# A depthwise convolution mix on eight cores: the order of every engine made anew, own rows permuted in DRAM, a bias added by ScalarE

**Trace summary.** The page is one execution under the profiler, slowest core; times in us unless marked ns, Lnnn a source line. Parts: engine busy times, 40 slices in busy tenths (PEclk is TensorE's granted clock), DMA queues, the critical chain, the costliest instruction groups (busy, mean ns, idle before and its releaser), DMA issues.

```text
span 95.0 us, 1284 instructions; the slowest of 8 cores (92.5 to 95.0 us)
## 1 busy us (share of the span) xinstructions
PE 73.9 (78%) x432; PEld 69.2 (73%) x432; DVE 52.6 (55%) x102; ACT 29.2 (31%) x63; POOL 39.6 (42%) x61
## 2 busy tenths in 40 slices
PE   5998688989997729596619999999992009999960
PEld 5996678979975638495519997899990009999950
DVE  3932655765598504502486101579999698004891
ACT  5960471544379561604311122294000000000000
POOL 7802033598439980000054000029999998000000
PEclk9999999999999996559995559999999975589998
DMA  1978899999999987000063000081384214200131
GB/s 42 265 160 148 297 303 306 301 314 307 297 324 355 292 180 290 38 0 0 0 175 95 0 0 0 0 215 51 86 235 158 108 66 158 110 0 0 55 110 55
DMA packets 4998, 14.00 MB, mean 147 GB/s; under 512 B 896, under 2 KB 1536, under 8 KB 4736
## 3 DMA queue, kind: packets, MB, share of 16 engines
q1 hardware_dynamic: 4272, 12.75, 46.2%
q10 hardware_dynamic: 720, 1.18, 3.4%
HBM read 11.83 MB, written 2.10 MB: 147 GB/s over the span
## 4 chain that ended last, share of the span: by engine, by line
PE 44%; DVE 21%; POOL 11%; DMA 7%; issue 7%; ACT 4%; SPq 2%; POOLq 0%; DVEq 0%; ACTq 0%
PE ps L1006 31%; PE ps L886 9%; DMA rows<-x_rows_dram 7%; DVE x_own L811 6%; POOL x_own L605 5%; POOL x_own L596 5%; DVE bn L634 3%; DVE bands L700 3%; DVE xn L669 3%; SPq L361 2%; DVE dev L655 2%; ACT xT L335 2%; DVE xT L335 1%; ACT junk L436 1%; PE ps L896 1%
## 5 line engine op out<-in xcount | busy, mean ns | idle before, releaser
L1006 PE MATMUL ps<-bands,xT 128*128 128x192 f32 x256 | 53.3, 361 | 7.6 <-DVE x_own L811 6.7
L1006 PEld LDWEIGHTS ps<-bands,xT 128*128 128x128 f32 x256 | 47.2, 213 | 8.1 <-issue 7.0
L886 PE MATMUL ps<-pack_a_sb,xn 128*128 128x128 f32 x72 | 12.3, 306 | 5.9 <-ACT xT L335 4.0
L596 POOL TENSOR_TENSOR x_own<-x_own,bmix 128x512 f32<-128x512 f32 (+2 forms) x10 | 10.7, 1088 | 11.9 <-DVE bmix L800 11.9
L886 PEld LDWEIGHTS ps<-pack_a_sb,xn 128*128 128x128 f32 x72 | 9.6, 157 | 8.1 <-issue 6.2
L811 DVE SCALAR_TENSOR_TENSOR x_own<-ps,wt,x_own 128x512 f32<-128x512 f32 (+2 forms) x18 | 10.1, 572 | 7.9 <-PE ps L1006 6.5
L453 ACT COPY y_own<-ps 128x384 f32<-128x384 f32 x16 | 7.6, 475 | 19.5 <-PE ps L1006 19.5
L335 DVE COPY xT<-ps 128x512 f32<-128x512 f32 x8 | 5.5, 690 | 14.4 <-PE ps L886 14.4
L811 DVE SCALAR_TENSOR_TENSOR mix<-y_own,wt,mix 128x512 f32<-128x512 f32 x8 | 11.4, 1457 | 0.1
L634 DVE BATCH_NORM_STATS2 bn<-rows 128x6 f32<-128x512 f32 x12 | 7.9, 681 | 1.1 <-DMA rows<-x_rows_dram 1.1
L335 ACT COPY xT<-ps 128x512 f32<-128x512 f32 (+1 forms) x12 | 6.2, 513 | 7.0 <-PE ps L886 6.9
(11 more groups left out here) (75 smaller groups left out, 51.9 us busy)
## 6 DMA issues: line engine op xcount, KB each, us to landing
rows<-x_rows_dram SPq DMA_DIRECT2D x7, 512.0 KB, 9.7
bands<-bands_dram SPq DMA_DIRECT2D x16, 168.0 KB, 3.5
bands<-bands_dram SPq DMA_DIRECT2D x16, 132.0 KB, 4.4
x_own<-x_tiles_dram SPq DMA_DIRECT2D x2, 1024.0 KB, 8.1
out_dram<-x_own ACTq DMA_DIRECT2D x4, 256.0 KB, 2.1
out_dram<-x_own SPq DMA_DIRECT2D x3, 256.0 KB, 2.0
rows<-x_rows_dram SPq DMA_DIRECT2D x2, 256.0 KB, 3.3
pack_g_sb<-pack_g_dram SPq DMA_DIRECT2D x1, 333.5 KB, 11.4
```

Of the source, the lines that this page charges most:

```text
L596: nc.gpsimd.tensor_tensor(x, x, bmix[:, 2 * first:2 * (first + n)].unsqueeze(2).broadcast_to((P, 2 * n, SPX)), ALU.add).then_inc(biased, 1)
L886: last = nc.tensor.matmul(ps[:, bank, n * P:(n + 1) * P], xn[:, group, at:at + WIN], ident[:, :], start=True, stop=True, is_transpose=True)
L1006: ins = nc.tensor.matmul(out[:, half, :, :, :], xT[:, c, 2 * BC * role:2 * BC * role + P], rhs, start=(role == 0), stop=(role == 1))
```

**Starting point.**

| | before |
|---|---|
| time, median of 3 runs (lowest to highest) | 96.18 us (96.0 to 96.53) |
| the profiled execution's own time | 96.79 us |
| its span, the slowest core (all cores) | 95.0 us (92.5 to 95.0) |
| PE busy | 73.9 us (78%) |
| DVE busy | 52.6 us (55%) |
| POOL busy | 39.6 us (42%) |
| ACT busy | 29.2 us (31%) |
| mean granted TensorE clock, core 0 | 0.888 |
| moved by DMA | 14.00 MB |

**Computes.**

```python
x3, x5, x7 = (dwconv(gn(x), w, b, pad) for w, b, pad in ((w3, b3, 1), (w5, b5, 2), (w7, b7, 3)))
x_out = einsum('bchw,oc->bohw', concat([x3, x5, x7], 1), w_pw) + b_pw
g = mean(x_out, (2, 3))
logits = mish(g @ w_a1.T + b_a1) @ w_a2.T + b_a2
weights = softmax(logits, 1)                                  # (32, 3)
out = x + einsum('bk,bkchw->bchw', weights, stack([x3, x5, x7], 1))
# x: (32, 128, 32, 32) f32; gn: group norm, 32 groups of 4 channels
```

**Change tried.** The list of every engine is put in another order. In the convolution group 3 is turned at pairs 13 to 15, around the logits, which stand at pair 14 and no longer at pair 16; the statistics of rows 1 to 7 and the gate's matmuls stand earlier. 18 warm-up matmuls become 13, of which 5 wait for row 0's halves. Row 5's statistics go from ScalarE to VectorE. For units 0 to 3 ScalarE weighs branch 0 and adds the bias, VectorE adds branches 1 and 2 to x_own and then the weighed tile, and GpSimd adds nothing there. The own rows lie in DRAM in the order that the transposes want, so that the normalisation reads and writes contiguously. Row 1 is loaded ahead of the first bands, the third bands ahead of rows 6 and 7, and the stores of units 0 to 3 are issued by SyncE.

```diff
-ACT_ROWS = (4, 5)
+ACT_ROWS = (4,)
...
+        zeroings = (2, 1, 1)
...
+        own_pixels = rows[:, 0:OWN, :].rearrange("p r (h w o) -> p r h o w", w=OCT_W, o=OCT)
+
+        def columns(q, js, top, bottom, lo):
+
+            if q:
+                return pixels[:, NJ * q + js.start:NJ * q + js.stop, top:bottom, lo:lo + PAD]
+            octet, at = divmod(lo, OCT_W)
+            return own_pixels[:, js, top:bottom, octet, at:at + PAD]
...
             load_rows(0)
             sp.dma_start(packs["pack_b"][:, :], t["pack_b"][:, :]).then_inc(pack_b_in, 16)
+            load_rows(1)
             load_bands(0)
-            load_rows(1)
             load_rows(2)
             load_rows(3)
             load_bands(1)
             load_rows(4)
             load_rows(5)
+            load_bands(2)
             load_rows(6)
             load_rows(7)
-            load_bands(2)
             sp.dma_start(packs["pack_g"][:, :], t["pack_g"][:, :]).then_inc(gate_in, 16)
             load_bands(3)
...
+            for u in range(EVICTED_UNITS):
+                sp.wait_ge(x_added, u + 1)
+                store(sp, u)
...
-                nc.scalar.activation(mix[:, first:first + n, :], branch(u, 0), ACT.Copy, scale=wt[:, 0:1]).then_inc(weighed, 1)
+                act.wait_ge(bias_mixed, BMIX)
+                for c in range(2 * first, 2 * (first + n)):
+                    at = c % 2 * SPX
+                    last = nc.scalar.activation(mix[:, c // 2, at:at + SPX], y_own[:, c // 2, at:at + SPX], ACT.Identity,
+                                                bias=bmix[:, c:c + 1], scale=wt[:, 0:1])
+                last.then_inc(weighed, 1)
...
             evict(0)
             corners(0)
             evict(1)
+            place(1, 0)
             evict(2)
-            place(1, 0)
+            place(1, 2)
             evict(3)
-            place(1, 2)
+            place(1, 4)
             evict(4)
-            place(1, 4)
+            row_sums(0)
+            row_means()
             evict(5)
-            row_sums(0)
-            evict(6)
-            row_sums(1)
-            row_means()
-            evict(7)
             row_squares(0)
-            evict(8)
-            row_squares(1)
             row_variances()
             place(2, 0)
+            evict(6)
+            place(2, 2)
+            evict(7)
+            place(2, 4)
+            evict(8)
+            corners(1)
             evict(9)
-            corners(1)
-            place(2, 2)
-            place(2, 4)
             evict(10)
-            place(3, 0)
-            evict(11)
-            place(3, 2)
-            place(3, 4)
             act.wait_ge(hid_weights, 1)
             nc.scalar.activation(w_hid[:, :], ps[:, GATE_BANK, 160:160 + NK * NH], ACT.Copy).then_inc(hid_copied, 1)
             nc.scalar.activation(b_hid[:, :], ps[0:NH, GATE_BANK, 140:141], ACT.Identity,
                                  bias=b_a1[:, 0:1]).then_inc(hid_copied, 1)
-            evict(12)
-            evict(13)
+            evict(11)
             act.wait_ge(gate_dve, GATE_CLAMPED)
             nc.scalar.activation(gate[:, 2, :], gate[:, 1, :], ACT.Exp).then_inc(gate_act, 1)
-            evict(14)
+            evict(12)
+            place(3, 0)
+            evict(13)
             act.wait_ge(gate_dve, GATE_MAX)
             nc.scalar.activation(sm[:, 0:3], ps[:, GATE_BANK, 128:131], ACT.Exp, bias=sm[:, 4:5],
                                  accum_out=sm[:, 5:6]).then_inc(gate_act, 1)
+            place(3, 1)
+            place(3, 2)
+            evict(14)
+            place(3, 3)
+            place(3, 4)
...
-            for u in range(EVICTED_UNITS):
-                act.wait_ge(x_added, u + 1)
-                store(nc.scalar, u)
...
+            nc.gpsimd.memset(bands[:, 0, W // 2:W, :].rearrange("p w x -> p (w x)"), 0.0).then_inc(bands_zeroed[0], 1)
...
-            def add_mix(u):
-
-                first, n = UNITS[u]
-                pool.wait_ge(biased, u + 1)
-                pool.wait_ge(mixed, u + 1)
-                x = x_own[:, first:first + n, :]
-                nc.gpsimd.tensor_tensor(x, x, mix[:, first:first + n, :], ALU.add).then_inc(x_added, 1)
...
-            for u in range(len(UNITS)):
+            for u in range(EVICTED_UNITS, len(UNITS)):
                 add_bias(u)
-                if 0 < u <= EVICTED_UNITS:
-                    add_mix(u - 1)
...
-                    to = xn[:, r, PAD * W + top * W:PAD * W + bottom * W]
-                    nc.vector.tensor_scalar(to.rearrange("p (h w o) -> p h o w", o=OCT, w=OCT_W),
-                                            pixels[:, r, top:bottom, :].rearrange("p h (o w) -> p h o w", w=OCT_W),
+                    nc.vector.tensor_scalar(xn[:, r, (PAD + top) * W:(PAD + bottom) * W], rows[:, r, top * W:bottom * W],
                                             neg_mean[:, r:r + 1], scale[:, r:r + 1], ALU.add, ALU.mult).then_inc(normed, 1)
...
-            nc.vector.memset(bands[:, 0, :, :].rearrange("p w x -> p (w x)"), 0.0).then_inc(bands_zeroed[0], 1)
+            nc.vector.memset(bands[:, 0, 0:W // 2, :].rearrange("p w x -> p (w x)"), 0.0).then_inc(bands_zeroed[0], 1)
...
-            row_stats(2)
+            row_stats(2, (1,))
             normalise(1)
             row_stats(3, (0,))
             place(1, 1)
             row_stats(3, (1,))
-            place(1, 3)
             aggregate(2)
             deviations(2)
-            row_stats(6)
+            place(1, 3)
             variances(2)
+            row_stats(5)
+            normalise(2)
             product_sums(0)
-            normalise(2)
-            normalise(3)
+            row_stats(6, (0,))
             place(2, 1)
-            place(2, 3)
+            row_stats(6, (1,))
             row_stats(7)
             aggregate(3)
-            place(3, 1)
-            place(3, 3)
+            place(2, 3)
             row_strips(1, DVE_STRIPPED)
             column_strips(1, DVE_STRIPPED)
             deviations(3)
+            normalise(3)
             variances(3)
...
-                own = (mix if u < EVICTED_UNITS else x_own)[:, first:first + n, :]
+                own = x_own[:, first:first + n, :]
                 return nc.vector.scalar_tensor_tensor(own, branch(u, k), wt[:, k:k + 1], own, ALU.mult, ALU.add)
 
             def add_and_go_on(u, k):
@@ -819,13 +820,22 @@
             for u, (first, n) in enumerate(UNITS):
                 if u < EVICTED_UNITS:
                     dve.wait_ge(evicted, first + n)
-                    dve.wait_ge(weighed, u + 1)
+                    dve.wait_ge(x_in[0], 16)
                 else:
-                    dve.wait_ge(biased, u + 1)
+                    dve.wait_ge(biased, u - EVICTED_UNITS + 1)
                     dve.wait_ge(conv_done, first + n)
                     add_and_go_on(u, 0)
                 add_and_go_on(u, 1)
-                add_branch(u, 2).then_inc(mixed, 1)
+                last = add_branch(u, 2)
+                if u < EVICTED_UNITS:
+                    own = x_own[:, first:first + n, :]
+                    added[0] += 1
+                    last.then_inc(branch_added, 1)
+                    dve.wait_ge(branch_added, added[0])
+                    dve.wait_ge(weighed, u + 1)
+                    nc.vector.tensor_tensor(own, own, mix[:, first:first + n, :], ALU.add).then_inc(x_added, 1)
+                else:
+                    last.then_inc(mixed, 1)
...
-                if at == (0, 3):
-                    group_means(1)
-                if at == (1, 1):
+                if at == (0, 1):
                     group_vars(1)
+                if at == (2, 2):
+                    turn(1, 0)
                 if at == (3, 0):
-                    turn(1, 0)
+                    turn(1, 1)
                 if at == (3, 2):
-                    turn(1, 1)
+                    turn(1, 2)
                 if at == (4, 0):
-                    turn(1, 2)
+                    turn(1, 3)
                 if at == (4, 2):
-                    turn(1, 3)
-                if at == (5, 0):
                     turn(1, 4)
-                if at == (5, 2):
+                if at == (4, 3):
                     group_means(2)
-                if at == (6, 1):
+                if at == (5, 3):
                     group_vars(2)
+                if at == (6, 2):
+                    turn(2, 0)
+                if at == (7, 0):
+                    turn(2, 1)
+                if at == (7, 2):
+                    turn(2, 2)
                 if at == (8, 0):
-                    turn(2, 0)
+                    turn(2, 3)
                 if at == (8, 2):
-                    turn(2, 1)
-                if at == (9, 0):
-                    turn(2, 2)
+                    turn(2, 4)
                 if at == (9, 2):
-                    turn(2, 3)
+                    group_means(3)
                 if at == (10, 0):
-                    turn(2, 4)
-                    turn(3, 0)
+                    hidden_weights()
```

(70 more changed lines are left out.)

**Outcome.** New time over old: 0.876, so faster.

The changed kernel takes 84.16 us (83.56 to 84.55, 4 runs) against 96.09 us (95.24 to 96.53) of the kernel before beside it: a ratio of 0.876, interval 0.866 to 0.886. In some executions one die runs slower at a lower granted clock: a ratio with an interval is of the undisturbed executions alone, medians and ranges are of all, and the profiled executions of the kernel before and of three of the experiments are of the slower sort. The forecast was 89.7 us, in a range that ended at 86.0. The profiled execution of the changed kernel took 84.22 us, with a span of 82.4 us on its slowest core, core 3, and spans from 77.6 us on the others.

A forecast was written before the change was run, and what follows sets the result against it. It took TensorE's list up to the gate, and behind it the bank pair 24 wants, to bound the kernel. Terms: 5.5 (stall) + 2 (clock) + 2 (waits) - 3 (new waits) = 6.5 us, so 89.7 us, range 86.0 to 93.5.

The forecast's parts named there:

- waits were to save 2 us: Ahead of the gate: earlier turns, earlier statistics and the contiguous normalisation should save 2 us of TensorE's waits.
- the waits of 4.0 and 3.4 us: Ahead of the gate: TensorE's waits on ScalarE's placing, 4.0 us, and on the deviations, 3.4 us, in the kernel before.
- the stall of 6.7 us was to give back 5.5: Behind the gate: TensorE's standstill before pair 24; about 5.5 of its 6.7 us were to go.
- The moved work: Behind the logits: two pairs (2.6 us) and most of group 3's transposes were to fill TensorE's stall.
- not about 14: Behind the gate: pair 24's bank was to come free about 2 us sooner after the weights.
- VectorE's passes for the bound: Behind the gate: VectorE's twelve passes over units 0 to 3, 0.65 to 1.46 us each, were to set the pace.
- the 32 small ScalarE passes run beside VectorE and cost nothing: Behind the gate: ScalarE's 32 small passes were to be hidden beside VectorE, at no cost.
- The clock behind the gate was to give back 2 us of 2.9: Pairs 24 to 29: with no long idle stretch the clock should hold up, worth 2 of 2.9 us lost.
- 3 us for new waits: Set against the gains: 3 us for waits the new order makes, row 5 on VectorE and bands behind row 1.

**Why the prediction was wrong.**

The direction was right and the size was half: 6.5 us forecast, 11.9 measured. The main cause of the outcome is that TensorE no longer waits ahead of the gate, and so keeps its full clock there; the gate's logits come 13.3 us sooner (61.5 to 48.2 us into the span), while the part behind them stayed 34 us long.

**Ahead of the gate: waits were to save 2 us.** This is the step that failed most. From pair 0 to the logits TensorE's idle time fell from 8.0 to 2.3 us, and its granted clock rose from 0.85 to 1.00, worth another 7.8 us by difference: 13.5 us where 2 stood. The prediction had the waits of 4.0 and 3.4 us before it and took a quarter of them, and it priced the clock behind the gate only. Yet the clock was lowest ahead of it, and fell twice: from 35 to 45 us of the kernel before, behind waits on ScalarE's places, and to 0.50 from 50 to 55 us, right behind a gap of 2.85 us. These stretches of the kernel before, core 0, show it (length, busy time and records of PE, PEld, DVE, ACT and POOL, granted clock, DMA share, GB/s):

```profile
35.00:40.00 5.00, 4.01 (x20) 3.51 (x21) 2.17 (x5) 1.49 (x7) 0.89 (x6) 0.61 0.55 191
40.00:45.00 5.00, 4.18 (x21) 3.82 (x20) 0.69 (x1) 1.30 (x3) 0.00 (x0) 0.71 0.00 0
45.00:50.00 5.00, 2.15 (x16) 1.83 (x15) 3.05 (x9) 0.97 (x2) 1.33 (x1) 0.98 0.36 93
50.00:55.00 5.00, 5.00 (x21) 4.83 (x21) 1.80 (x6) 0.89 (x4) 1.02 (x1) 0.50 0.12 35
```

PE is busy all of the last stretch, and gets through 21 records in it. A busy engine hid the cost. The second fall is on all eight cores (0.50 to 0.59), the first on cores 0, 2, 4 and 7 alone; on cores 3, 5 and 6 the clock is worth 4.9 us by the same difference. The Trainium skill, in "TensorE: Matmul & The Clock Gate", section "Part 1: The HAM clock gate (the "warmup" mystery)", has the engine at 1.2 GHz once it has idled and at 2.4 GHz once it has been busy; this case's rows agree, 0.50 behind a gap and 1.00 where the gap was taken away. Not every gap costs the clock here: a wait of 1.9 us for the normalisation stands in the changed kernel on all eight cores, and the clock fell behind it on one, where the stretch to the logits is 1.6 us longer.

**What made the second gap** was not in the prediction. VectorE's deviations of rows 4 to 7 stood behind its places of group 3, which waited for transposes. With group 3 and the gate's matmuls put back where they were, the changed kernel took 92.94 us, 8.8 more than the change by the medians (7.9 when each is taken against the kernel before beside it). With VectorE's deviations then moved ahead of one place, and nothing else, it took 87.69, 5.3 less (4.2 against the kernels before). Of the wait of 2.8 us that this line removed, 1.2 us is a product of 128x4 that VectorE takes in 1.32 us beside a product of GpSimd and in 0.16 us otherwise. With only the gate's matmuls back it took 85.99, about 2 us above the change. So most of what group 3's move brought is one wait and the half clock behind it, and the gate's own earlier place is worth about 2 us. Group 3 put back with the gate left early was not tried. The rest of the gain, 4.0 us (the kernel with both put back against the kernel before beside it), goes to the other lists and loads; row 5's statistics on VectorE together with the corner copies behind the places gave 3.3 us, tried on the kernel before, and the first fall of the clock was on no core then. How the rest is shared with the contiguous normalisation, whose pass fell from 1.05 to 0.88 us in the mean, the order of the loads and the stores on SyncE was not tried apart.

**Behind the gate: the stall of 6.7 us was to give back 5.5.** It gave back 2.7; 4.0 us are left. The moved work was there to fill it, as forecast, but the bank came free late: 17.0 us behind the weights (49.2 to 66.15), not about 14. The prediction took VectorE's passes for the bound. In the kernel before they are done at 74.95 us, and VectorE then waits for GpSimd, which had been adding since 63.60; both engines set that time:

```profile
75.88 3.77 DVE L811 SCALAR_TENSOR_TENSOR x_own<-ps,wt,x_own 128x512 f32<-128x512 f32 x5 [0.93 <-POOL x_own L596]
```

In the changed kernel VectorE's own twelve passes take 9.6 us, about the 10.5 forecast. The step that failed is "the 32 small ScalarE passes run beside VectorE and cost nothing". They start only when ScalarE has placed group 3, at 52.15 us, take 10.7 us at one pass in 335 ns, and VectorE idles 4.1 us for them. With one wide pass of 512 columns a unit and the bias of units 0 to 3 left out, the kernel took 80.18 us, 4.0 less. With the old mixing of units 0 to 3 it took 85.45, about the same as the change: the bank came free 17.4 us behind the weights, as there too ScalarE begins only when group 3 is placed. The Trainium skill, in "ScalarE: Activation LUTs", section "What ACT_TABLE_LOAD costs", gives an ACTIVATE 186 ns and 0.833 ns a column, about 93 ns more for each of scale and bias that is a column operand, and an overlap of about 93 ns: an estimate by it is 425 ns a pass and 332 ns from one to the next. The trace agrees, with 427 and 335.

**The clock behind the gate was to give back 2 us of 2.9.** It gave back 0.3: the 48 records took 10.46 us, not 10.73, as the stall ahead of them, though shorter, is still there; by the median of the eight cores they took 9.72 and not 10.75. With the one wide pass and no bias the stall fell to 1.8 us, and the same records took 8.04 us at a clock of 1.00 on all eight cores. So what the clock did not give back here, the small passes and their bias kept away.

**Set against it: 3 us for new waits.** The convolution starts 3.9 us later on the slowest core, so the size was nearly right, but by luck, as the reason was another. Bands and row 5 do not delay its start: on five of the eight cores pair 0 starts at 14.4 to 15.1 us, where the kernel before has 14.1 to 15.7. On cores 3, 5 and 7 the first group's 18 transposes took 4.07, 4.07 and 3.47 us, where the others took 2.16. On core 5 the granted clock is 0.50 in them, so a low clock is the likely reason on all three; on core 3 TensorE had also stood still for 2.0 us for row 0. The warm-ups that now wait for row 0 are not needed for it: one core of the kernel before took 3.58 us over these transposes at a clock of 0.58, and one core of the kernel before with row 5 moved took 4.07 us at 0.50. But it is commoner with them, on 27 of 48 cores in six kernels that have the new warm-ups against 2 of 16 in two that have the old. The warm-ups were not put back alone.

The terms as measured on the slowest cores: 5.7 + 7.8 + 2.7 + 0.3 - 3.9 = 12.6 us, which is 95.0 - 82.4. As forecast they were 2 + 5.5 + 2 - 3 = 6.5.

**What to carry to other kernels.**

Read a granted clock of one half as a wait that is still being paid: count the records of one kind that TensorE gets through in a stretch, not its busy time, and look for the gap ahead of it. In this case a gap of 2.8 us cost 4 to 5 us with what followed, though a gap of 1.9 us cost its own length alone on seven of eight cores. When an engine's list mixes two jobs, ask of each short operation that another engine waits for what stands ahead of it in its own list: here one line moved was worth 4 to 5 us. And count small passes by their fixed cost before calling them hidden.

**What was not expected of the hardware.**

VectorE's product of 128x4, both operands in SBUF, took 1.32 us while GpSimd multiplied 128x588 from SBUF, where both ended together, and 0.16 us when GpSimd's was all but over (it ran from 43.06 to 44.39 us, and VectorE's began at 44.27). In the same way eight passes of 128x512 took 1457 ns each beside GpSimd's additions and 849 ns where GpSimd had fewer; there they add to x_own and not to mix. The Trainium skill, in "SBUF — State Buffer", section "Who interferes with whom", states that a VectorE instruction with two SBUF inputs contends with a GpSimd instruction that reads SBUF, and calls the port pair that they share an exclusive lock; the product's 1.32 us beside GpSimd's 1.33 agree.

The granted clock of a profile's stretch can miss a slow part: on core 3 of the changed kernel it reads 1.00 from 10 to 15 us, while 16 transposes take 3.66 us there, 0.23 us each, against 0.11 later on the same core. Core 5 takes the same 4.07 us for the group's 18 transposes, and its granted clock reads 0.50 in them. Durations of one kind of instruction tell such a part where the clock row does not.
